# Full attention: exponentials of one key block on VectorE, one output bank, and GpSimd for the chunk split and the last normalisation

## The chip, the cores and the metric

The kernel runs on one core of a Trainium2 chip. The metric is the device time of one execution in microseconds (us); each engine of the core (TensorE, ScalarE, VectorE, GpSimd, and SyncE, which issues transfers) runs its own instruction list and waits on semaphores.

## The reference

The input x is 4 sequences of 2048 tokens with 256 features in float32. Cut to its core:

```python
x = layernorm(x + causal_attention(x))        # 16 heads of 16 features, output projection
q, k, v = split(x @ W_qkv + b_qkv)            # 16 heads again
attn = softmax(q k^T / sqrt(16)) v            # full attention: no mask
gate = softmax(x @ W_gate + b_gate)           # 8 experts, the top 2 weighted by their gate
moe = sum_e combine[e] * (x @ W_experts[e] + b_experts[e])
out = layernorm(x + attn + moe)
```

## The kernel before

The program runs in stages: projections and a bound of the scores for the first layer, causal attention (`attend(k, 1, weights)`), a middle stage (output projection, layer norm, experts, projections of the second layer), and full attention (`attend(k, 2)`). The change is in `attend`, and what it moves is on the path of `layer == 2` alone.

Full attention works in 16 rounds (4 sequences x 4 groups of 4 heads). A round holds 4 query tiles of 512 tokens (`QT`, `t`) and 16 key blocks of 128 tokens (`kb`). A pair of tile and block is a quad, numbered n = 0 to 63 in `quads`; a quad has two units of two heads each. Below, one tile's 16 quads are called a lap, and the place of a quad is its position in its lap.

For each unit TensorE makes two score matmuls (`scores`, L917, queries and keys stacked on 49 rows) into one of three score buffers of two PSUM banks each (`NSC = 3`). ScalarE takes the exponential of the unit, 128 x 1024, into one of 8 buffers `prob` (L1005). TensorE multiplies the four heads' `prob` by the values (`values`, L934) and sums over the key blocks of the lap in PSUM bank 6 or 7, by `t % 2`. The order on TensorE is written out in `step(n)`: for each unit of quad n it waits for the exponential (`probs_ready`) and issues the scores three units ahead; then comes one of four transposes of the tile before, if it is due (`o_turn`, L943, in places 2 to 5), and then the values of quad n. There is no other order: a wait holds all that stands behind it on its engine.

When a lap ends, VectorE copies the output bank to SBUF (`copy_out`, L1072, `o_copied`), TensorE transposes it back into the same bank, and VectorE normalises it (`normalise`: a reciprocal L1038, a product L1042, and the sum into the residual `tok` L1047, `o_read`).

Queries and keys arrive as chunks: q of 512 queries, k of 512 keys, so 8 chunks in a round. SyncE loads a chunk into one of four buffers `raw_heads`; VectorE splits it into its high and low parts with two passes over 113 x 1024 (`split_raw`, L1029 and L1031) as soon as the scores that read the old contents are done (`freed`, `split_at`).

In the last round of a sequence VectorE also makes the layer norm's statistics of each tile (`last_norm`: L1055, L1059), GpSimd takes the root (L886, L888), VectorE applies it (L1063), and GpSimd stores the rows (L891). In the first layer GpSimd masks the exponentials on the diagonal (L875).

Of the kernel before, what the change touches and what calls it, by code (L numbers as in the profile page):

```python
# [39 lines left out]
P = 128  # L40
# [3 lines left out]
G = 4  # L44
# [29 lines left out]

def at(r, per, c):

    return (r + 1) * per + c
# [7 lines left out]
def product(k, out, x, xs, w, ws, x_moves=False):  # L85
# [7 lines left out]
    return last  # L93

# [14 lines left out]
class Build:  # L109


    def __init__(self, nc, ctx, args, out):
# [8 lines left out]
        self.raw = self.sb("raw_heads", [P, NRAW, G // 2, QT], F32)  # L121
        self.raw_loaded = {l: {(x, c): self.sem(f"{x}_loaded{c}_{l}") for x in "qk" for c in range(NT)} for l in (1, 2)}
# [544 lines left out]
def attend(k, layer, weights=None):  # L667
# [22 lines left out]
    quads = causal_order() if causal else [(t, kb) for t in range(NT) for kb in range(NKB)]  # L690
# [3 lines left out]
    units = [(n, pairs) for n, (t, kb) in enumerate(quads)  # L694
# [21 lines left out]
    freed = {("q", c): last_quad[c] for c in range(NT)} | {("k", c): last_of_chunk[c] for c in range(NT)}  # L716
    needed = {("q", c): first_quad[c] for c in range(NT)} | {("k", c): first_of_chunk[c] for c in range(NT)}
    chunks = sorted(freed, key=lambda x: (freed[x], needed[x]))
# [13 lines left out]
    assert NX == 2 * NRAW and all(split_at[x] + 6 < NQ + needed[x] for x in chunks)  # L732
# [13 lines left out]
    with ExitStack() as ctx:  # L746
# [13 lines left out]
        mask_due = sem("mask_due")  # L760
# [10 lines left out]
        if layer == 2:  # L771
# [7 lines left out]
            o_n = sb("o_n", [P, 2, SUB, G, DK], F32)  # L779
            stored = sem("out_stored")  # L780
# [21 lines left out]
        OSTEPS = 3 if layer == 2 else 2  # L802

        with nc.Block() as block:

            @block.sync
            def _(sp):
# [17 lines left out]
                def load_round(last, piece=None):  # L825
# [9 lines left out]
                    for _, what, n in sorted(events):  # L835
                        if what == 0:

                            alone(sp, k)
                            sp.wait_ge(pv_done, at(last, NQ, last_of_chunk[n] + 1))
                            load_v(sp, r, n)  # L840
                        elif what == 1:
# [4 lines left out]
                            else:  # L846
                                sp.wait_ge(ready[chunks[n + NRAW]], at(last, 2, 2))
                            load_raw(sp, r, chunks[n])
# [11 lines left out]
            if causal:  # L860
                @block.gpsimd
                def _(pool):
                    pool.sem_inc(masked, masks_to[-1])
                    with rounds(k, mybir.EngineType.Pool, R) as r:
                        for u, (n, pairs) in enumerate(units):
                            if edge[n]:

                                pool.wait_ge(probs_ready, at(r, NU, u + 1))
                                pool.sem_inc(mask_due, 1)
# [8 lines left out]
            if layer == 2:  # L878
                @block.gpsimd
                def _(pool):  # L880
                    pool.sem_inc(rstd_ready, 2 * NT)
                    out_f = k.out.rearrange("b (n p) d -> p (b n) d", p=P)
                    with rounds(k, mybir.EngineType.Pool, B) as b:
                        for t in range(NT):
                            pool.wait_ge(ln_step, at(b, 8 * NT, 8 * t + 8))
                            nc.gpsimd.tensor_tensor(var[:, :], mv[:, :, 1], k.eps[:, :], ALU.add).then_inc(rstd_ready, 1)  # L886
                            pool.wait_ge(rstd_ready, at(b, 2 * NT, 2 * t + 1))
                            nc.gpsimd.tensor_tensor(rstd[:, :], var[:, :], k.mhalf[:, :], ALU.pow).then_inc(rstd_ready, 1)  # L888
                            pool.wait_ge(normed, at(b, SUB * NT, SUB * (t + 1)))
                            rows = bass.ds(b * NKB + t * SUB, SUB)  # L890
                            pool.dma_start(out_f[:, rows, :], k.tok[:, rows, :]).then_inc(stored, 16)  # L891
# [3 lines left out]
            def _(pe):  # L895
# [26 lines left out]
                def values(r, n):  # L922
                    t, kb = quads[n]
                    w0 = off(t, kb)
                    if n == first_quad[t]:

                        pe.wait_ge(o_read, at(r, OSTEPS * NT, OSTEPS * (t - 1)))
                    if n == first_of_chunk[kb // SUB]:
                        pe.wait_ge(v_loaded[kb // SUB], at(r, 16, 16))
                    if edge[n]:  # L930
                        pe.wait_ge(masked, at(r, masks_to[-1], masks_to[n]))
                    for j in range(G):
# [690 lines left out]
```

## Time and profile before

| what | value |
|---|---|
| time, median of 3 runs | 3821.51 us (3821.37 to 3824.12) |
| time of the profiled execution | 3827.93 us |
| span of its trace | 3826.3 us |
| mean granted clock of TensorE | 0.986 |
| busy, share of the span: TensorE / weight loads / VectorE / ScalarE / GpSimd | 96% / 39% / 35% / 82% / 9% |
| exponentials, all of L1005 | 3200, 2887.5 us busy |

A row that groups instructions gives their count, the time in which the engine was busy with them, and the mean duration of one in ns. Instructions of one engine overlap in the pipeline, so a mean can be longer than the spacing of starts: the pace is the busy time divided by the count. Busy time of TensorE comes from modelled ends of matmuls; the starts say more. A float32 matmul shows as two records: the 8 value matmuls of a quad are 4 heads.

### The profile page before, as it was taken

What the parts mean: (1) busy time and instruction counts of PE and PEld (TensorE: products, weight loads), DVE (VectorE), ACT (ScalarE), POOL (GpSimd) and SP (SyncE); (2) the same over time, 40 slices, a digit from 0 to 9 for tenths busy, and PEclk for the clock granted to TensorE, in tenths of its full rate; (3) what the DMA queues carried; (4) which work ended last, traced back from release to release, by engine and by line L of the source; (5) the groups of instructions that cost most, each with busy time, mean ns of one, the idle gap of its engine ahead of it and who ended that gap; (6) DMA issues with size and microseconds to landing.
All of it is one profiled execution on the core that took longest, in us unless ns stands there. A gap on an engine that the chain in (4) does not pass through costs nothing. (4 is left out here: it accounts for less than half of the span.)

```text
span 3826.3 us, 73754 instructions
## 1 busy us (share of the span) xinstructions
PE 3673.5 (96%) x24512; PEld 1492.6 (39%) x24512; DVE 1321.8 (35%) x2726; ACT 3144.0 (82%) x3643; POOL 354.1 (9%) x532
## 2 busy tenths in 40 slices
PE   7889999999999899999889999999999999999998
PEld 6623333333333778787722222222222222222222
DVE  2233343433332677777622212222221222221222
ACT  5689999999998122222189999999999999999998
POOL 3212222222221000000000000000000000000000
PEclk9989999999999899999989999999999999999999
DMA  5532222222221111111111111111111111111100
GB/s 192 185 87 66 62 71 66 61 59 61 59 61 28 51 51 58 51 62 47 44 46 47 36 31 34 48 36 36 38 38 36 36 40 36 44 30 38 36 20 23
DMA packets 164563, 205.77 MB, mean 54 GB/s; under 512 B 97032, under 2 KB 124176, under 8 KB 164112
## 3 DMA queue, kind: packets, MB, share of 16 engines
q1 hardware_dynamic: 161936, 193.05, 17.9%
q0 software_dynamic: 2304, 8.39, 0.7%
q8 instruction: 205, 3.36, 0.4%
q14 instruction: 118, 0.97, 0.1%
HBM read 140.50 MB, written 60.82 MB: 53 GB/s over the span
## 5 line engine op out<-in xcount | busy, mean ns | idle before, releaser
L1005 ACT ACTIVATE prob<-ps 128x1024 f32<-128x1024 f32 (+2 forms) x3200 | 2887.5, 1227 | 43.1 <-PE ps L917 41.4
L934 PE MATMUL ps<-prob,v_keys 128*17 128x512 f32 (+2 forms) x13312 | 1677.1, 576 | 24.6 <-POOL prob L875 21.1
L917 PE MATMUL ps<-q_stack,k_stack 49*128 49x512 f32 (+3 forms) x6656 | 1327.0, 459 | 52.8 <-DVE q_stack L1031 41.3
L917 PEld LDWEIGHTS ps<-q_stack,k_stack 49*128 49x128 f32 x6656 | 571.7, 184 | 1574.1 <-ACT prob L1005 1453.2
L1072 DVE COPY o_sb<-ps 128x512 f32<-128x512 f32 x128 | 88.4, 691 | 1242.2 <-PE ps L934 1197.7
L934 PEld LDWEIGHTS ps<-prob,v_keys 128*17 128x17 f32 x13312 | 220.8, 95 | 421.9 <-issue 323.6
L875 POOL TENSOR_SCALAR_AFFINE_SELECT prob<-prob 128x256 f32<-128x256 f32 (+1 forms) x384 | 228.5, 597 | 846.9 <-ACT prob L1005 846.1
L1038 DVE RECIPROCAL rs<-ps 128x16 f32<-128x16 f32 x128 | 32.9, 257 | 742.7 <-PE ps L943 742.7
L1530 DVE SCALAR_TENSOR_TENSOR x<-ps,comb,x 128x256 f32<-128x256 f32 x464 | 223.3, 481 | 34.9 <-PE ps L92 15.0
L92 PE MATMUL ps<-we_high,x1t_high 128*128 128x512 f32 x512 | 208.1, 407 | 9.4 <-DVE x L1530 7.5
L92 PE MATMUL ps<-we_low,x1t_high 128*128 128x512 f32 x512 | 202.6, 396 | 0.0
L1387 ACT ACTIVATE x1t_high<-ps 128x512 fp32r<-128x512 f32 x32 | 17.4, 595 | 217.5 <-PE ps L1272 217.5
L886 POOL TENSOR_TENSOR var_out<-mv_out,eps 128x4 f32<-128x4 f32 x16 | 3.0, 190 | 1905.9 <-DVE mv_out L1059 1905.9
L1031 DVE SCALAR_TENSOR_TENSOR q_stack<-raw_heads,stack,q_stack 113x1024 fp32r<-113x1024 f32 x128 | 166.6, 1301 | 4.6
L1031 DVE SCALAR_TENSOR_TENSOR k_stack<-raw_heads,stack,k_stack 113x1024 fp32r<-113x1024 f32 x128 | 165.4, 1292 | 5.2 <-DVE k_stack L1029 0.7
L92 PE MATMUL ps<-we_high,x1t_low 128*128 128x512 f32 x512 | 162.1, 398 | 0.0
L1029 DVE TENSOR_SCALAR k_stack<-raw_heads,stack 113x1024 fp32r<-113x1024 f32 x128 | 105.1, 821 | 107.4 <-PE ps L917 68.2
L943 PE MATMUL ps<-ident,o_sb 128*128 128x128 f32 x512 | 139.0, 314 | 1.7 <-DVE o_sb L1072 1.7
L1029 DVE TENSOR_SCALAR q_stack<-raw_heads,stack 113x1024 fp32r<-113x1024 f32 x128 | 105.6, 825 | 23.0 <-DMA raw_heads<-minus_shift 18.6
L1392 ACT ACTIVATE expd<-logit 128x32 f32<-128x32 f32 x16 | 3.7, 230 | 133.7 <-DVE logit L1480 133.7
L92 PEld LDWEIGHTS ps<-we_high,x1t_high 128*128 128x128 f32 x512 | 97.0, 189 | 41.1 <-DVE x L1530 11.2
L943 PEld LDWEIGHTS ps<-ident,o_sb 128*128 128x128 f32 x512 | 60.8, 139 | 120.0 <-issue 115.1
(123 smaller groups left out, 2145.0 us busy)
## 6 DMA issues: line engine op xcount, KB each, us to landing
raw_heads<-q_heads SPq DMA_DIRECT2D x768, 64.0 KB
raw_heads<-k_heads SPq DMA_DIRECT2D x768, 64.0 KB, 2.2
v_ones<-v SPq DMA_DIRECT2D x32, 544.0 KB, 3.0
v_keys<-v_ones SPq DMA_DIRECT2D x128, 136.0 KB, 2.4
q_heads<-head SPq DMA_DIRECT2D x32, 512.0 KB, 2.6
k_heads<-head SPq DMA_DIRECT2D x32, 512.0 KB, 2.6
xt_raw<-in_xt SPq DMA_DIRECT2D x16, 512.0 KB, 5.8
xr<-in_x SPq DMA_DIRECT2D x16, 512.0 KB, 3.5
```

The lines of the kernel that those rows point to most:

```text
L92: last = k.nc.tensor.matmul(out, held, moving, start=n == 0, stop=n == len(terms) - 1)
L875: nc.gpsimd.affine_select(part, part, steps, ALU.is_ge, 0.0, base=0, channel_multiplier=-1).then_inc(masked, 1)
L917: last = nc.tensor.matmul(ps[:, sc + e, columns(n, pairs, pair)], kst[rows, pair, kb * P:(kb + 1) * P], qst[rows, pair, t * QT + w0:(t + 1 ...
L934: last = nc.tensor.matmul(ps[32 * j:32 * j + VW, 6 + t % 2, w0:QT], vt[:, kb, j, :], prob[:, u % NPR, j % 2, columns(n, units[u][1], j // 2)],
L943: last = nc.tensor.transpose(ps[:, 6 + t % 2, p * P:(p + 1) * P], o_sb[:, t % 2, p * P:(p + 1) * P], k.ident[:, :])
L1005: nc.scalar.activation(to, of, ACT.Exp, scale=SCALE).then_inc(probs_ready, 1)
L1029: nc.vector.tensor_scalar(dst, raw[rows, slot[x], :, :], sign, one, ALU.mult, ALU.add).then_inc(ready[x], 1)
L1031: nc.vector.scalar_tensor_tensor(dst, raw[rows, slot[x], :, :], keep, dst.bitcast(F32), ALU.mult, ALU.add).then_inc(ready[x], 1)
L1038: nc.vector.reciprocal(rs[:, t % 2, :, :], o[:, :, :, DK]).then_inc(o_read, 1)
L1072: nc.vector.tensor_copy(o_sb[:, t % 2, :], ps[:, 6 + t % 2, :]).then_inc(o_copied, 1)
L1387: nc.scalar.activation(dst[:, c, :], ps[:, 6 + c, :], ACT.Copy).then_inc(then, 1)
L1530: nc.vector.scalar_tensor_tensor(dst, ps[:, (n // 2) % 4, (n % 2) * D:(n % 2 + 1) * D], comb[:, t % 2, s, e:e + 1], acc[:, s, :], ALU.mult ...
```

## The change

In full attention alone:

- Key block 3 (`OWN_KB`) of every lap, put at place 8, is taken from ScalarE. Its four heads' scores (`scores_of_own`) go one head at a time into PSUM bank 7, in places 7, 8, 14 and 15 of the lap before. VectorE scales and clamps each head's scores as it reads them (`own_powers`), then makes 2 to their power in SBUF, in two pairs of heads: two passes over 128 x 1024 for the whole part (`own_scale`), seven for the fraction's polynomial and the product (`own_fraction`).
- All tiles sum their output in bank 6 (`o_bank`); the transposes go to bank 7 (`turned_bank`). The first values of a lap wait for `copy_out` of the lap before, and the transposes also for the reads of the own scores.
- Chunks are split by GpSimd with three passes over 113 x 1024 (two with one input, one with two), not by VectorE with two. The turns that `split_at` kept clear of are no longer avoided in full attention.
- The last normalisation of rows is applied by GpSimd with two passes over 128 x 1024, each with two inputs; VectorE keeps the statistics (`last_stats`).
- VectorE's order in a lap is written out in `cycle`. Semaphore increments `pool_due` and `load_due` are added ahead of GpSimd passes and loads.

The diff, cut to its core:

```diff
+OWN_KB = 3
+OWN_PLACE = 8
+OWN_SCORES = (-9, -8, -2, -1)
...
+    def full_order():
+        kbs = [kb for kb in range(NKB) if kb != OWN_KB]
+        kbs.insert(OWN_PLACE, OWN_KB)
+        return [(t, kb) for t in range(NT) for kb in kbs]
...
-            if start - 2 <= n < end:
+            if causal and start - 2 <= n < end:
...
+        o_bank = lambda t: 6 + t % 2 if causal else 6
+        turned_bank = lambda t: 6 + t % 2 if causal else 7
...
+                    def split_raw(r, x, count, before):
+                        dst, of, sign, one, keep = parts_of(r, x)
+                        pool.wait_ge(raw_loaded[x], at(r, 16 * NXD[x[0]], 16 * NXD[x[0]]))
+                        pool.sem_inc(pool_due, 1)
+                        nc.gpsimd.tensor_scalar(dst, of, sign, one, ALU.mult, ALU.add).then_inc(ready[x], 1)
...
+                        nc.gpsimd.tensor_scalar(low[0:PAIR + ROWS + 1, :, :], of, keep, None, ALU.mult).then_inc(low_kept, 1)
...
+                        nc.gpsimd.tensor_tensor(dst, low[0:PAIR + ROWS + 1, :, :], dst.bitcast(F32), ALU.add).then_inc(ready[x], 1)
+                    def last_norm(b, t):
...
+                        nc.gpsimd.tensor_tensor(centred[:, :, :], rows, over(mv[:, :, 0]), ALU.subtract).then_inc(normed, 1)
...
+                        nc.gpsimd.tensor_tensor(rows, centred[:, :, :], over(rstd[:, :]), ALU.mult).then_inc(normed, 1)
...
+                    def group(r, b, last, final=False):
+                        for n in range(NQ + EARLY + 8):
+                            for j, x in enumerate(chunks):
+                                if n == split_at[x] and not final:
+                                    pool.wait_ge(scores_ready, at(r, NU, of_quad[freed[x]][-1] + 1))
...
+                                    split_raw(r + 1, x, j + 1, before)
+                            if last and n - 2 in turned_at:
+                                last_norm(b, turned_at.index(n - 2))
...
-                    if n == first_quad[t]:
+                    if n == first_quad[t] and causal:
                         pe.wait_ge(o_read, at(r, OSTEPS * NT, OSTEPS * (t - 1)))
+                    elif n == first_quad[t]:
+                        pe.wait_ge(o_copied, at(r, NT, t))
...
+                def scores_of_own(r, t, h):
+                    if h == 0:
+                        pe.wait_ge(ready["q", t], at(r, 2, 2))
+                        pe.wait_ge(ready["k", OWN_KB // SUB], at(r, 2, 2))
+                        pe.wait_ge(o_read, at(r, OSTEPS * NT, OSTEPS * (t - 1)))
+                    pe.wait_ge(own_read, at(r, G * NT, G * t + h))
+                    rows = slice(h % 2 * PAIR, h % 2 * PAIR + ROWS + 1)
+                    nc.tensor.matmul(ps[:, 7, :], kst[rows, h // 2, OWN_KB * P:(OWN_KB + 1) * P],
+                                     qst[rows, h // 2, t * QT:(t + 1) * QT], start=True, stop=True).then_inc(own_ready, 1)
...
+                    for round, t, h in own_scores[n]:
+                        if not (final and round):
+                            scores_of_own(r + round, t, h)
...
+                def own_powers(r, t, pair):
+                    for e in range(2):
+                        h = 2 * pair + e
+                        dve.wait_ge(own_ready, at(r, G * NT, G * t + h + 1))
+                        nc.vector.tensor_scalar(power[:, pair, e, :], ps[:, 7, :], SCALE * LOG2E, LEAST_POWER, ALU.mult,
+                                                ALU.max).then_inc(own_read, 1)
...
+                def own_scale(r, t, pair):
...
+                    step(1, nc.vector.tensor_scalar(whole[:, :, :], y, MAGIC, None, ALU.add))
+                    nc.vector.tensor_scalar(scale_bits[:, :, :], whole[:, :, :].bitcast(I32), 23, None,
+                                            ALU.logical_shift_left).then_inc(own_step, 1)
+                def own_fraction(r, t, pair):
...
+                    step(3, nc.vector.scalar_tensor_tensor(y, whole[:, :, :], MAGIC, y, ALU.subtract, ALU.subtract))
+                    step(4, nc.vector.tensor_scalar(whole[:, :, :], y, c[5], c[4], ALU.mult, ALU.add))
+                    step(5, nc.vector.tensor_tensor(whole[:, :, :], whole[:, :, :], y, ALU.mult))
+                    for n in (3, 2, 1):
+                        step(9 - n, nc.vector.scalar_tensor_tensor(whole[:, :, :], whole[:, :, :], c[n], y, ALU.add, ALU.mult))
+                    dve.wait_ge(pv_done, at(r, NQ, NKB * (t - 1) + OWN_PLACE + 1))
+                    nc.vector.scalar_tensor_tensor(own_prob[:, 2 * pair:2 * pair + 2, :], whole[:, :, :], c[0],
+                                                   scale_bits[:, :, :].bitcast(F32), ALU.add, ALU.mult).then_inc(own_done, 1)
+                def cycle(r, b, g, t, last, final):
+                    then = None if final and t == NT - 1 else (r + (t + 1) // NT, (t + 1) % NT)
+                    if then:
+                        own_powers(*then, 0)
+                        own_scale(*then, 0)
+                        own_fraction(*then, 0)
+                        own_powers(*then, 1)
+                        own_scale(*then, 1)
+                    copy_out(r, t)
+                    if then:
+                        own_fraction(*then, 1)
+                    normalise(r, b, g, t)
+                    if last:
+                        last_stats(r, b, t)
```

## Rows read from the trace of the kernel before

**Rows 1.** Busy time by stretch: start and end, length, each engine's busy us (instructions), granted clock, DMA.

```profile
2500.00:3000.00 500.00, 499.42 (x3345) 142.06 (x3345) 117.11 (x207) 500.00 (x547) 8.04 (x12) 1.00 0.15 39
```

**Rows 2.** The chain that ended last, full attention: start us, us, what.

```profile
3385.30 0.99 PE ps L934 x8
3387.14 0.98 PE ps L934 x8
...
3414.64 0.99 PE ps L934 x8
```

**Rows 3.** Timeline of TensorE's matmuls around a turn: start us, length us, instruction.

```profile
2497.40 0.73 PE L917 MATMUL ps<-q_stack,k_stack 49*128 49x512 f32 x4
...
2498.32 1.05 PE L934 MATMUL ps<-prob,v_keys 128*17 128x512 f32 x8
2499.30 0.73 PE L917 MATMUL ps<-q_stack,k_stack 49*128 49x512 f32 x4
...
2501.20 0.73 PE L917 MATMUL ps<-q_stack,k_stack 49*128 49x512 f32 x4
2501.86 1.05 PE L934 MATMUL ps<-prob,v_keys 128*17 128x512 f32 x8
2502.85 0.73 PE L917 MATMUL ps<-q_stack,k_stack 49*128 49x512 f32 x4
```

**Rows 4.** VectorE's groups from 2000 to 3700 us: count, busy us, mean ns, idle.

```profile
L1031 DVE SCALAR_TENSOR_TENSOR q_stack<-raw_heads,stack,q_stack 113x1024 fp32r<-113x1024 f32 x59 | 75.8, 1285 | 2.1
...
L1029 DVE TENSOR_SCALAR q_stack<-raw_heads,stack 113x1024 fp32r<-113x1024 f32 x59 | 47.6, 807 | 1.4 <-DVE tok L1063 0.8 <-PE ps L917 0.5
L1072 DVE COPY o_sb<-ps 128x512 f32<-128x512 f32 x58 | 40.1, 691 | 789.6 <-PE ps L934 789.6
L1042 DVE TENSOR_TENSOR o_n<-ps,rs 128x256 f32<-128x256 f32 x58 | 24.6, 424 | 2.0
L1047 DVE TENSOR_TENSOR tok<-o_n,tok 128x256 f32 x51 | 21.7, 425 | 10.8 <-DVE o_n L1042 8.9
L1038 DVE RECIPROCAL rs<-ps 128x16 f32<-128x16 f32 x58 | 14.9, 257 | 459.1 <-PE ps L943 459.1
L1055 DVE BATCH_NORM_STATS2 stats_out<-tok 128x6 f32 x32 | 11.2, 414 | 1.1
```

**Rows 5.** Timeline of the last tile's end, where nothing else runs.

```profile
3811.97 1.05 PE L934 MATMUL ps<-prob,v_keys 128*17 128x512 f32 x8 [0.86 <-ACT prob L1005]
3813.13 0.69 DVE L1072 COPY o_sb<-ps 128x512 f32<-128x512 f32 x1 [14.60 <-issue]
...
3813.88 0.66 PE L943 MATMUL ps<-ident,o_sb 128*128 128x128 f32 x4 [0.86 <-DVE o_sb L1072]
3814.57 0.26 DVE L1038 RECIPROCAL rs<-ps 128x16 f32<-128x16 f32 x1 [0.75 <-PE ps L943]
3814.86 0.42 DVE L1042 TENSOR_TENSOR o_n<-ps,rs 128x256 f32<-128x256 f32 x1
```

**Rows 6.** GpSimd's groups over the whole span, columns as in rows 4.

```profile
L490 POOL TENSOR_TENSOR xt_low<-xt_raw,xt_high 128x1024 fp32r<-128x1024 f32 x16 | 38.3, 2393 | 1.3
L488 POOL CAST xt_high<-xt_raw 128x1024 fp32r<-128x1024 f32 x16 | 16.6, 1038 | 0.0
```

**Rows 7.** Timeline of VectorE and GpSimd at two places of the causal attention.

```profile
255.89 1.73 DVE L1031 SCALAR_TENSOR_TENSOR k_stack<-raw_heads,stack,k_stack 113x1024 fp32r<-113x1024 f32 x1
255.90 0.64 POOL L875 TENSOR_SCALAR_AFFINE_SELECT prob<-prob 128x512 f32<-128x512 f32 x1 [3.52 <-ACT prob L1005]
...
263.79 1.28 DVE L1031 SCALAR_TENSOR_TENSOR q_stack<-raw_heads,stack,q_stack 113x1024 fp32r<-113x1024 f32 x1
263.94 1.40 POOL L875 TENSOR_SCALAR_AFFINE_SELECT prob<-prob 128x256 f32<-128x256 f32 x1 [2.13 <-ACT prob L1005]
265.00 0.90 DVE L1029 TENSOR_SCALAR k_stack<-raw_heads,stack 113x1024 fp32r<-113x1024 f32 x1
```

**Rows 8.** Busy time by stretch at the start of the full attention, columns as in rows 1.

```profile
1911.50:1935.00 23.50, 15.19 (x58) 4.12 (x58) 8.30 (x8) 12.06 (x14) 0.00 (x0) 0.50 0.24 58
```

More of the change, by code:

```diff
@@ L731, in attend @@
     assert causal or max(split_at.values()) < NQ + EARLY
-    assert NX == 2 * NRAW and all(split_at[x] + 6 < NQ + needed[x] for x in chunks)
+    assert NX == 2 * NRAW and all(split_at[x] + 4 < NQ + needed[x] for x in chunks)
     early = EARLY_SLOTS[layer]
@@ L802, in attend, with parts_of @@
         OSTEPS = 3 if layer == 2 else 2
+        o_bank = lambda t: 6 + t % 2 if causal else 6
+        turned_bank = lambda t: 6 + t % 2 if causal else 7
+        def parts_of(r, x):
+            kind, c = x
+            rows = slice(0, PAIR + ROWS + 1)
+            dst = (qst if kind == "q" else kst)[rows, :, c * QT:(c + 1) * QT]
+            sign, one, keep = (k.stack[rows, int(kind == "k"), n:n + 1] for n in range(3))
+            return dst, raw[rows, slot[x], :, :], sign, one, keep
         with nc.Block() as block:
@@ L892, in _ @@
+                    batch(B - 1, True)
                     pool.wait_ge(stored, 16 * N_BLOCKS)
@@ L966, in step @@
                     values(r, n)
+                if not causal:
+                    pe.sem_inc(own_ready, G * NT)
                 for u in range(NSC):
                     scores(0, 0, u)
+                if not causal:
+                    for h in range(G):
+                        scores_of_own(0, 0, h)
                 for n in range(EARLY):
@@ L1121, in _, with causal_rounds, batch @@
-                batch(B - 1, 0, True)
+                def causal_rounds():
+                    for x in chunks:
+                        dve.sem_inc(ready[x], 2)
+                    for x in ("k", 0), ("q", 0):
+                        split_raw(0, x)
+                    done = len(weights.pieces())
+                    for r in range(done):
+                        group(r, r // NG, r % NG, r, first=r == 0)
+                    def batch(b, final):
+                        with rounds(k, mybir.EngineType.DVE, NG - 1) as g:
+                            group(b * NG + g, b, g)
+                        group(b * NG + (NG - 1), b, NG - 1, None, final)
+                    with rounds(k, mybir.EngineType.DVE, B - 1 - done // NG) as i:
+                        batch(i + done // NG, False)
+                    batch(B - 1, True)
@@ new lines, in full_rounds, with batch @@
+                def full_rounds():
+                    for x, n in ((ln_step, 8 * NT), (own_read, G * NT), (own_step, 2 * PASSES * NT), (own_done, 2 * NT)):
+                        dve.sem_inc(x, n)
+                    for pair in range(2):
+                        own_powers(0, 0, pair)
+                    for pair in range(2):
+                        own_scale(0, 0, pair)
+                        own_fraction(0, 0, pair)
+                    def batch(b, final):
+                        with rounds(k, mybir.EngineType.DVE, NG - 1) as g:
+                            for t in range(NT):
+                                cycle(b * NG + g, b, g, t, False, False)
+                        for t in range(NT):
+                            cycle(b * NG + (NG - 1), b, NG - 1, t, True, final)
+                    with rounds(k, mybir.EngineType.DVE, B - 1) as b:
+                        batch(b, False)
+                    batch(B - 1, True)
```

176 lines of the change are left out of this document (110 added, 66 removed).

## The prediction

> **What bounds the kernel now.** I read the busy time by stretch first, then the chain that ended last, then TensorE's timeline of one tile turn. In 500 us of the full attention ScalarE is busy for all 500.00 us with 547 exponentials, 0.914 us each; VectorE is busy for 117 us and GpSimd for 8 [rows 1]. The chain shows the lap: one query tile (16 key blocks, 32 exponentials) takes 3414.64 - 3385.30 = 29.34 us, at 1.84 us a block away from the tile's edge [rows 2]. There are 16 rounds of 4 laps, so 64 laps hold 1878 us of the span; the change touches nothing outside them but shared semaphores.
>
> ScalarE is not far ahead of TensorE. Just after a turn TensorE runs at its own pace, and one reads its cost there: from one block's scores to the next 1.65 us (0.66 for two pairs of scores, so 0.33 a pair, then 0.99 for eight value matmuls); with a transpose 1.90, so a transpose adds 0.26 [rows 3]. TensorE's own lap is now 12 x 1.65 + 4 x 1.90 = 27.4 us. So 29.3 can't fall below what TensorE needs after the change, however much ScalarE loses.
>
> **ScalarE.** Its lap loses 2 of 32 exponentials: 30 x 0.914 = 27.4 us. That is 1.8 us a lap, at most 117 us in all.
>
> **TensorE.** Fifteen blocks at 1.65 are 24.75; the own block has values alone, 0.99; four transposes 1.04; four own scores, each alone and behind a score on the same rows, so I price each as a pair, 0.33, together 1.32 (at the least the 0.26 that a transpose adds, 0.3 us less a lap). Sum 28.1 us. TensorE replaces ScalarE as the floor.
>
> **The lap's edge.** With one output bank, the first values of a tile wait for copy_out of the tile before, and in VectorE's order copy_out stands behind the read of the last own score (issued at place 15) and the two passes of own_scale. Count from that score's start. TensorE would come to the next tile's values after 0.33 + 0.99 + 0.66 = 1.98 us. VectorE starts to read after about 0.45 (a score pair lasts 0.40 [rows 3]), reads for 0.69 (the PSUM copy of 512), makes two passes of 0.81 (L1029, 1024 in SBUF) and copies for 0.69 [rows 4]; the hand-overs are 0.03 within VectorE and 0.06 to TensorE [rows 5]. Together 3.6 us. TensorE stands still for 1.6 us, where the two banks of before hid the copy. Lap 28.1 + 1.6 = 29.7 us: no gain is left, before GpSimd is looked at. Queued behind the waiting values are the next scores, so ScalarE starves too once its three score buffers are used.
>
> **VectorE's lap.** Reads 4 x 0.69; each pair three one-input passes of 0.81, one two-input pass of about 1.23 (L1047's 0.425 plus 768 more elements at L1031's rate) and five passes of 1.285: 10.1, twice; copy 0.69, normalise 0.26 + 0.42 + 0.42 [rows 4]. Sum 24.7 us, with 0.03 between instructions 25.4. It fits in 29.7, but with little slack: from the copy's end, seven passes of own_fraction end at 8.7, normalise is held by the fourth transpose until 9.5 and ends at 10.7; the first own score comes at 12.5 and is read at 13, the second by 15; own_scale and own_fraction run to 25.4, just after the third score (24.6); the fourth is read at 27.4. So there are about 3.5 us of slack before place 7 and half a us from place 8 to the edge.
>
> **GpSimd's passes collide with these.** The splits move to GpSimd: eight chunks a round, three passes each. Their prices by the nearest rows: a one-input pass of 1024 elements 1.04 (the cast), a two-input pass 2.39; so 1.04 + 1.04 + 2.39 = 4.47 a chunk [rows 6], 36 us of a round's 117, which GpSimd has. For the first pass (two per-partition scalars) the ends are 1.04 and 2.39; I take the cast, the same shape with one input.
>
> The first attention shows what happens when both engines want SBUF. At 255.9 VectorE's L1031 starts with a GpSimd select of 0.64 and takes 1.73 in place of 1.285: it loses 0.44, the select less 0.2. At 263.9 a GpSimd select of 256 elements, shorter than the 0.64 of 512, comes 0.15 after an L1031 starts and lasts 1.40: it finishes 0.27 after L1031 does, and the L1029 behind that takes 0.90 in place of 0.81 [rows 4, 7]. So one waits for the other, and GpSimd gets in between two VectorE passes. I price a GpSimd pass at its time less 0.2 for VectorE: 0.84 + 0.84 + 2.19 = 3.87 a chunk, where VectorE runs on SBUF (about 80% of its lap; its PSUM reads are taken as free). The other bound is that GpSimd gets in only when VectorE reads PSUM or idles, some 6.5 us a lap against a mean need of 9: then laps grow by about 2.5 us.
>
> The Trainium skill (SBUF — State Buffer, Who interferes with whom) calls the port pair that GpSimd shares with VectorE an exclusive lock: a VectorE instruction in a two-port mode or with two SBUF inputs, and a GpSimd one that reads SBUF, block each other for the whole instruction. The rows agree in direction; by the page's price, the whole pass, a chunk costs 4.47 and 120 chunks up to 72 us more than my sum, an estimate of 4277.
>
> Where the chunks fall: a q chunk is freed when the scores of its tile's last block are done, in place 14; k0, k1, k2 in places 1, 5, 10 of the fourth lap, and k3 and q3 together in its place 14.
>
> Laps 1 to 3 of a round: the q split starts near 24.2, its first pass gets in at 25.4 behind own_fraction, its second runs under the reads, and its third, 2.19, stands in front of own_scale and so of the copy: 29.7 + 2.2 = 31.9 us.
>
> Lap 4: k0 and k1 fall in own_fraction and normalise. 8.7 + 3.87 + 3.87 + 1.2 makes 17.6; 1.1 of it overlaps PSUM reads, so normalise ends at 16.5, and the first own score, which waits for it in TensorE's queue with all values behind it, starts 4 us late. Reads of two scores to 19.1, own_scale to 20.8; own_fraction 8.5 with k2 and k3 (3.87 each) to 36.9 (less a short hidden part); two reads with the score between to 38.95; q3's third pass to 41.0; own_scale and copy to 43.4 us.
>
> **The sum.** A round is 3 x 31.9 + 43.4 = 139.1 against 4 x 29.34 = 117.4: +21.7, for 15 rounds (the last splits nothing) +326. Sixteen laps normalise rows on GpSimd: two two-input passes over 1024, 2 x 2.19 less 0.7 of slack, +59; the statistics that stay on VectorE (at least 4 x 0.41 [rows 4]) are hidden in the slack before place 7. At the start two chunks at 4.47 in place of 2.1, and VectorE's 23 us for the first own block with place 8 some 14 us away: +10, partly hidden by loads. At the end two wide passes, at most 4.8: +3. My passes with constants in place of pointers may be 0.06 cheaper each (L1047's fixed part against L1031's): 1 us a round, -16. Together +382 on the profiled execution's 3827.9 us (span 3826.3), 4210; that run lies 6.4 above the median 3821.5, so 4204, rounded to **4205 us**. I leave the clock out: between 1911.5 and 1935, where TensorE waited for the first chunks, it was granted 0.50, the 1.2 GHz level [rows 8], and lap 4's waits of 4 and 8 us may bring that back; up to 3 us a round, 45 in all, is a bound for the range.
>
> **Rivals.** (a) The ports hardly matter: polynomial passes and splits overlap. For it: many selects in the first attention are undisturbed; against it the two collisions above. Then the edge decides: 64 x (29.7 - 29.34) + 13 = +36, and with cheaper passes and own scores it lies between -0.1 and +0.4 a lap: 3825 to 3865 us, likeliest 3855. (b) Faster: the edge stall does not bind, because TensorE reaches the edge late anyway or VectorE has read the fourth score early. The lap is then TensorE's 28.1: 64 x 1.24 - 13 = -66, 3755 us. The point that decides is a stall under 1.2 us; I have 1.6. If TensorE too were hidden and ScalarE alone set the lap, the whole 117 us would come: 3705 us; against it stand the 1.65 and 0.33 of TensorE. The Trainium skill (Perfetto Trace Analysis, Identifying the Most-Contended Engine) takes ScalarE's occupancy at its face but not TensorE's matmul busy share, and by that ScalarE at 100% is the engine to relieve: this last case. (c) GpSimd gets in only in VectorE's gaps: 60 laps x 2.5 + 36 = 4005 to 4010. (d) The two-scalar pass costs 2.39 and the clock falls: 120 x 1.35 x 0.8 + 45 = +175, 4380.
>
> **How the numbers follow.** Alternating ports as summed, between (c) and the sum with the clock and the whole-pass price: 72%, own range 4000 to 4330. (a) 13%, (b) 8% (3% of it ScalarE alone), (d) 7%. The likeliest gives 4205. Range 3845 to 4330: outside lie (b), (d) and the cheap half of (a), under 20%. This kernel's runs tell 0.2% (7.6 us) from no change. Faster 8%, from (b); same 4%, from (a)'s low end; slower 88%.
>
> **What would show it.** Lap: 31 to 32 us three times, then over 40 with ScalarE's exponentials apart. Edge: values of place 0 waiting on copy_out by 1.6 us or more. Ports: polynomial passes with means well over 1.285 and 0.81, GpSimd passes well over 1.04 and 2.39. Lap 4: the first own score late behind normalise. I am wrong if VectorE's passes keep their means while GpSimd splits, if ScalarE stays near 100%, or if TensorE's lap goes under 28.

## The result and the profile after

The changed kernel takes 4251.7 us (median of 4 runs, 4249.8 to 4255.4) against 3822.8 us for the kernel before (4 runs): ratio 1.112, 95% interval 1.110 to 1.114. The prediction was 4205 in a range of 3845 to 4330. The total hides two terms that missed in opposite directions; the experiments take them apart.

The busy time by stretch, in the kernel after (columns as in [rows 1]):

```profile
2500.00:3000.00 500.00, 426.66 (x2689) 118.80 (x2685) 409.64 (x384) 384.80 (x412) 230.20 (x96) 0.89 0.12 31
```

Against [rows 1], ScalarE fell from 500.00 to 384.80 us, VectorE rose from 117.11 to 409.64 and GpSimd from 8.04 to 230.20, yet only 412 exponentials were made in place of 547. No engine is full: what sets the lap is now a wait. The granted clock fell from 1.00 to 0.89. The waits of the full attention say on whom (2100 to 4100 us of the kernel after; us in total, times, longest):

```profile
ACT prob L1148 <- PE ps L1027: 434.0, 194, 9.7
...
PE ps L1053 <- DVE o_sb L1201: 174.5, 55, 4.2
...
PEld ps L1066 <- DVE power L1251: 155.4, 79, 8.8
...
PE ps L1066 <- DVE power L1251: 99.3, 28, 8.4
```

ScalarE starves for scores; TensorE waits 55 times, once at nearly every lap edge, for copy_out (L1201), and for VectorE's reads of the own scores (L1251). VectorE is late because its passes are long. Its groups and GpSimd's in the same stretch:

```profile
L1279 DVE SCALAR_TENSOR_TENSOR whole<-whole,power 128x1024 f32<-128x1024 f32 x335 | 485.8, 1450 | 11.5
L957 POOL TENSOR_SCALAR low_rows<-raw_heads,stack 113x1024 f32<-113x1024 f32 x111 | 369.3, 3327 | 0.0
L1282 DVE SCALAR_TENSOR_TENSOR own_prob<-whole,scale_bits 128x1024 f32<-128x1024 f32 x111 | 182.8, 1647 | 6.2
...
L1267 DVE TENSOR_SCALAR scale_bits<-whole 128x1024 int32<-128x1024 int32 x111 | 166.4, 1499 | 3.8
...
L960 POOL TENSOR_TENSOR q_stack<-low_rows,q_stack 113x1024 fp32r<-113x1024 f32 x56 | 148.2, 2646 | 4.7
...
L1266 DVE TENSOR_SCALAR whole<-power 128x1024 f32<-128x1024 f32 x111 | 135.7, 1222 | 14.1
L953 POOL TENSOR_SCALAR k_stack<-raw_heads,stack 113x1024 fp32r<-113x1024 f32 x55 | 107.8, 1960 | 66.5 <-PE ps L1027 65.3
```

The two passes of own_scale, L1266 and L1267, take 1.22 and 1.50 us on average where the shortest of each takes 0.69. One lap edge, in the timeline of the kernel after:

```profile
3022.44 3.80 POOL L957 TENSOR_SCALAR low_rows<-raw_heads,stack 113x1024 f32<-113x1024 f32 x1
...
3024.18 0.50 PE L1066 MATMUL ps<-q_stack,k_stack 49*128 49x512 f32 x1 [0.99 <-DVE power L1251]
...
3025.53 1.26 DVE L1266 TENSOR_SCALAR whole<-power 128x1024 f32<-128x1024 f32 x1
...
3025.59 0.73 PE L1027 MATMUL ps<-q_stack,k_stack 49*128 49x512 f32 x4
...
3026.32 2.66 POOL L960 TENSOR_TENSOR q_stack<-low_rows,q_stack 113x1024 fp32r<-113x1024 f32 x1
3026.82 2.71 DVE L1267 TENSOR_SCALAR scale_bits<-whole 128x1024 int32<-128x1024 int32 x1
...
3029.45 0.68 DVE L1201 COPY o_sb<-ps 128x512 f32<-128x512 f32 x1
...
3030.19 1.06 PE L1053 MATMUL ps<-prob,v_keys 128*17 128x512 f32 x4 [3.87 <-DVE o_sb L1201]
```

GpSimd's second split pass (L957) ends during the first pass of own_scale, its third (L960) gets in before the second, and that one (L1267) lasts 2.71 us: it ends 0.55 after GpSimd's. Only then comes copy_out, and TensorE's values start 6.0 us after the last own score's start (3030.19 less 3024.18). What follows is in the busy time by stretch:

```profile
3024.00:3029.60 5.60, 2.15 (x13) 0.61 (x13) 4.85 (x5) 3.29 (x4) 4.90 (x2) 1.00 0.00 0
3029.60:3036.42 6.82, 6.23 (x25) 1.49 (x25) 6.65 (x7) 2.10 (x3) 0.00 (x0) 0.50 0.21 60
```

The edge shown lies in a round whose rows are normalised. In the other rounds the wait for copy_out is 4.1 us behind tiles 1 and 2 (medians of 12 edges each), 2.0 behind tile 0 and 1.6 behind tile 3. After 5.6 us in which TensorE was busy for 2.15, it is granted 0.50, the 1.2 GHz level, for 6.8 us, and the matmuls of the next two places run at half pace. From 1990 to 4220 us the records hold 63 such stretches, 433 us together; in the kernel before there were none between 1990 us and the last tile's end.

In the fourth lap of a round k chunks fall into own_fraction. A part of one such lap, in the last round of a sequence, in the timeline of the kernel after:

```profile
3080.45 0.49 PE L1066 MATMUL ps<-q_stack,k_stack 49*128 49x512 f32 x1
...
3087.01 2.00 POOL L972 TENSOR_TENSOR centred<-tok,mv_out 128x1024 f32<-128x1024 f32 x1
...
3087.29 2.27 DVE L1276 TENSOR_SCALAR whole<-power 128x1024 f32<-128x1024 f32 x1
...
3089.19 2.12 POOL L976 TENSOR_TENSOR tok<-centred,rstd_out 128x1024 f32 x1 [0.18 <-POOL centred L972]
...
3089.59 2.80 DVE L1277 TENSOR_TENSOR whole<-whole,power 128x1024 f32<-128x1024 f32 x1
...
3092.43 8.37 DVE L1279 SCALAR_TENSOR_TENSOR whole<-whole,power 128x1024 f32<-128x1024 f32 x3
...
3094.08 2.84 POOL L957 TENSOR_SCALAR low_rows<-raw_heads,stack 113x1024 f32<-113x1024 f32 x1
...
3097.00 2.71 POOL L960 TENSOR_TENSOR k_stack<-low_rows,k_stack 113x1024 fp32r<-113x1024 f32 x1
...
3103.59 0.79 PE L1066 MATMUL ps<-q_stack,k_stack 49*128 49x512 f32 x1 [8.45 <-DVE power L1251]
```

Five passes that take 0.69, 1.22 and three times 1.22 us alone last 2.27, 2.80 and 8.37 beside GpSimd's: the first two beside the passes that normalise rows, the other three beside a split. The read of the third own score stands behind them on VectorE, and the fourth own score (3103.59) waits 8.45 us for it; in the rounds that do not normalise this wait is 5.7 us (median of 12). The first own score (3080.45) waits for nothing in the fourth lap, here or in any other round.

The laps, from one copy of an output bank to the next, run between these copies (the first of the kernel before, then the first and the last after; the last of before is in [rows 5]):

```profile
1963.86 0.69 DVE L1072 COPY o_sb<-ps 128x512 f32<-128x512 f32 x1 [14.14 <-PE ps L934]
```

```profile
1990.04 0.67 DVE L1201 COPY o_sb<-ps 128x512 f32<-128x512 f32 x1
...
4234.29 0.69 DVE L1201 COPY o_sb<-ps 128x512 f32<-128x512 f32 x1 [15.39 <-PE ps L1053]
```

The first copy is 26 us later. The 63 laps between take 2244.3 us against 1849.3 (3813.13 less 1963.86), 395 more. The rest of the span, to 4249.6, adds 2. That is the whole 423 us between the spans. Medians of the laps that end with tiles 0 to 3: 33.2, 34.0, 34.0, 39.0 us, 140.2 a round; before 29.2 to 29.4 each.

### The profile page after: what moved, and what is told of

It reads as the page before. It is cut to its first block, busy times and chain, and to the rows that moved or that the text cites. A ratio compares the mean times of both kernels' runs of the same rounds, so it can differ in the third digit from the quotient of the medians.

```text
span 4249.6 us, 77232 instructions
## 1 busy us (share of the span) xinstructions
PE 3768.4 (89%) x24512; PEld 1509.1 (36%) x24512; DVE 2791.8 (66%) x3814; ACT 3063.4 (72%) x3515; POOL 1393.9 (33%) x948
## 4 chain that ended last, share of the span: by engine, by line
PE 34%; DVE 14%; issue 6%; POOL 1%; DVEq 0%; DMA 0%; SPq 0%; ACT 0%; ACTq 0%; POOLq 0%
PE ps L1053 19%; PE ps L1027 12%; DVE whole L1279 4%; DVE whole L1266 3%; DVE power L1251 2%; PE ps L1066 2%; PE ps L1078 2%; DVE whole L1277 1%; DVE o_sb L1201 1%; DVE power L1275 1%; DVE whole L1276 1%; POOL low_rows L957 1%; POOL k_stack L960 0%; POOL q_stack L960 0%; DVE scale_bits L1267 0%
## 5 line engine op out<-in xcount | busy, mean ns | idle before, releaser
L1148 ACT ACTIVATE prob<-ps 128x1024 f32<-128x1024 f32 (+1 forms) x3072 | 2807.0, 1064 | 547.5 <-PE ps L1027 544.8
L1053 PE MATMUL ps<-prob,v_keys 128*17 128x512 f32 (+3 forms) x12800 | 1696.8, 603 | 216.4 <-DVE o_sb L1201 191.5
L1279 DVE SCALAR_TENSOR_TENSOR whole<-whole,power 128x1024 f32<-128x1024 f32 x384 | 557.1, 1451 | 13.2
L957 POOL TENSOR_SCALAR low_rows<-raw_heads,stack 113x1024 f32<-113x1024 f32 x128 | 427.2, 3337 | 0.0
L953 POOL TENSOR_SCALAR q_stack<-raw_heads,stack 113x1024 fp32r<-113x1024 f32 x64 | 91.0, 1421 | 1008.7 <-PE ps L1027 940.3
L1251 DVE TENSOR_SCALAR power<-ps 128x512 f32<-128x512 f32 x256 | 176.7, 690 | 323.0 <-PE ps L1066 309.3
L1201 DVE COPY o_sb<-ps 128x512 f32<-128x512 f32 x128 | 87.6, 684 | 374.7 <-PE ps L1053 374.7
L1066 PE MATMUL ps<-q_stack,k_stack 49*128 49x512 f32 x256 | 117.1, 457 | 116.8 <-DVE power L1251 116.8
L1282 DVE SCALAR_TENSOR_TENSOR own_prob<-whole,scale_bits 128x1024 f32<-128x1024 f32 x128 | 208.7, 1630 | 7.1
L1277 DVE TENSOR_TENSOR whole<-whole,power 128x1024 f32<-128x1024 f32 x128 | 198.4, 1550 | 4.4
L1267 DVE TENSOR_SCALAR scale_bits<-whole 128x1024 int32<-128x1024 int32 x128 | 186.7, 1458 | 4.4
L1275 DVE SCALAR_TENSOR_TENSOR power<-whole,power 128x1024 f32<-128x1024 f32 x128 | 176.1, 1375 | 0.0
```

The source lines that it names most:

```text
L957: nc.gpsimd.tensor_scalar(low[0:PAIR + ROWS + 1, :, :], of, keep, None, ALU.mult).then_inc(low_kept, 1)
L1053: last = nc.tensor.matmul(ps[32 * j:32 * j + VW, o_bank(t), w0:QT], vt[:, kb, j, :], p, start=n == first_quad[t], stop=n == last_quad[t])
L1148: nc.scalar.activation(to, of, ACT.Exp, scale=SCALE).then_inc(probs_ready, 1)
L1251: nc.vector.tensor_scalar(power[:, pair, e, :], ps[:, 7, :], SCALE * LOG2E, LEAST_POWER, ALU.mult, ALU.max).then_inc(own_read, 1)
L1275: step(3, nc.vector.scalar_tensor_tensor(y, whole[:, :, :], MAGIC, y, ALU.subtract, ALU.subtract))
L1277: step(5, nc.vector.tensor_tensor(whole[:, :, :], whole[:, :, :], y, ALU.mult))
```

## Experiments

Each edit is made to the changed kernel, and each ratio is to the kernel before. Laps are medians for tiles 0 to 3, as above.

**Splits made small.** GpSimd keeps its instructions and waits, but after the first round each split pass covers 8 of 512 columns, so the later chunks' data are not the reference's.

```diff
-                                    split_raw(r + 1, x, j + 1, before)
+                                    split_raw(r + 1, x, j + 1, before, 8)
```

> GpSimd's three split passes take 8 of 512 columns in every round after the first, so the chunks of later rounds keep the first round's queries and keys; waits and order stay. Collision theory (the passes of GpSimd and VectorE exclude each other, and that is most of the loss): laps fall from 33 to 39 us to 28.1 + 1.4 at the edge = 29.5, rows that are normalised still collide in 16 laps; 3850 to 3890 us. Rival, edge and clock (the wait for copy_out makes TensorE's clock fall at every lap, GpSimd matters little): about 31 us a lap, 3960 to 4000. Rival, VectorE's own 24 us of passes set the lap: over 4150.

Measured: 3891.5 us, ratio 1.018 (1.017 to 1.020); laps 29.75, 29.66, 29.66, 29.74. VectorE's groups (2100 to 3850 us), then TensorE's wait at the edge:

```profile
L1280 DVE SCALAR_TENSOR_TENSOR whole<-whole,power 128x1024 f32<-128x1024 f32 x351 | 430.0, 1225 | 12.1
...
L1268 DVE TENSOR_SCALAR scale_bits<-whole 128x1024 int32<-128x1024 int32 x117 | 81.6, 697 | 4.0
```

```profile
PE ps L1054 <- DVE o_sb L1202: 76.7, 59, 1.4
```

With GpSimd's passes short, VectorE's last 1.225 and 0.70 us, TensorE waits 1.3 us at an edge (76.7 by 59), and the lap is the 29.7 predicted for the edge alone. (Its two parts each miss by 0.3 us: the wait was summed as 1.6, and TensorE's own lap as 28.1 where 28.4 is left.) So 360 of the 429 us come with the length of GpSimd's passes.

**The copy first.** copy_out moves ahead of own_scale of the second pair.

```diff
-                        own_scale(*then, 1)
                     copy_out(r, t)
                     if then:
+                        own_scale(*then, 1)
                         own_fraction(*then, 1)
```

> copy_out moves ahead of the second own_scale in VectorE's order; nothing else changes. Collision theory: TensorE's wait at the edge shrinks from 4 us to under 1, but the blocked passes stay on VectorE's lap: laps 30 to 31 three times and 37 once, 4030 to 4130 us. Edge and clock: the whole loss of the first three laps goes, 3900 to 3980. VectorE's sum alone: its lap is as long as before, 4200 to 4250.

Measured: 4157.6 us, 1.088 (1.086 to 1.090); laps 35.8, 29.1, 29.1, 41.2. Its waits:

```profile
PE ps L1066 <- DVE tok L1181: 149.5, 51, 7.8
...
PE ps L1053 <- DVE o_sb L1201: 7.1, 35, 0.3
```

The edge wait is gone, and tiles 1 and 2 are faster than before the change. In the two laps into which the k chunks and the first splits of the next round fall, the wait moves to normalise (L1181), for which the first own score waits, and those laps grow by 2 to 3 us. The order at the edge is worth 5 us in two laps of four; the collisions themselves stay, and for that the total missed its expectation.

**The second pass in another form.** GpSimd's L957 gets a second operation that adds nothing.

```diff
-nc.gpsimd.tensor_scalar(low[0:PAIR + ROWS + 1, :, :], of, keep, None, ALU.mult)
+nc.gpsimd.tensor_scalar(low[0:PAIR + ROWS + 1, :, :], of, keep, 0.0, ALU.mult, ALU.add)
```

> GpSimd's second split pass, one multiplication by a per-partition scalar, which takes at least 2.84 us, gets a second operation that adds the constant 0, the form of the first pass, which takes 1.19; results are the same. If the form of the instruction is what makes it long, it falls to about 1.2 and, by the collision theory, 1.65 us leave the path at each edge and 6 us in the fourth lap: 15 rounds x 11 = 165, 4060 to 4110 us. Edge and clock theory: the edge alone gains, 4 x 1.65 a round, 4130 to 4160. If the length has another cause: 4250.

Measured: 4236.0 us (4219 to 4243), 1.109 (1.107 to 1.111): at most 16 us, where some 165 were expected. GpSimd and VectorE (2100 to 4100 us):

```profile
L957 POOL TENSOR_SCALAR low_rows<-raw_heads,stack 113x1024 f32<-113x1024 f32 x112 | 178.3, 1592 | 0.0
...
L1266 DVE TENSOR_SCALAR whole<-power 128x1024 f32<-128x1024 f32 x113 | 166.5, 1473 | 14.3
```

The pass fell from 3.33 to 1.59 us on average, its shortest from 2.84 to 1.11: the form made it long. But an edge still waits 2.4 us on average (136.9 us in 56 waits, against 174.5 in 55), because the third pass now meets L1266 (1.47 us against 1.22), the fourth lap is 41.1 against 39.0, and the clock is at 0.50 for 451 us of the span, against 433 in the changed kernel. Behind tiles 1 and 2 the wait itself fell from 4.1 to 2.9 us, but there the stretch at 0.50 behind it grew from 3.4 to 6.8 us, and the lap between these two edges takes 34.0 us as before. So the time wasn't in the length of that pass alone.

**The splits back on VectorE.** From the second round VectorE splits with its two passes of before, GpSimd only normalises, and the own block stays.

```diff
                     normalise(r, b, g, t)
+                    if not final:
+                        if t < NT - 1:
+                            next_chunk(r, "q", t)
...
+                        if t == NT - 1:
+                            for x in (("k", 2), ("k", 3), ("q", 3)):
+                                next_chunk(r, *x)
```

> VectorE splits the chunks again with its two passes, placed behind normalise (k1 behind the first own_fraction), from the second round on; GpSimd only normalises rows. Collision theory: no chunk collides; VectorE has 24 us of passes and 4.2 of splits in a lap of about 29.7, the fourth lap a few us more: 3860 to 3930 us. Rival, VectorE's work sets the lap: the splits are added in full, 4000 or more.

Measured: 4024.2 us, 1.054 (1.052 to 1.056); laps 33.95, 29.66, 29.66, 32.4. L1279's counterpart lasts 1.225 us, and the two laps without k splits are edge-only laps again. The others miss upward, and the total lies where the expectation put the rival, VectorE's work: in the lap of tile 0 TensorE's scores wait 2.3 us for a k chunk that VectorE splits behind normalise (L1162, 32.4 us in 14 waits), and in the lap of tile 3 the first own score waits 1.1 us for a split (16.0 us in 14 waits). With a whole block VectorE has no room for the k chunks there. Who splits matters, but VectorE is no free place either.

**TensorE kept busy at the edge.** Twelve score matmuls into bank 7, which nothing reads, are issued ahead of the wait for copy_out.

```diff
+                        pe.wait_ge(own_read, at(r, G * NT, G * (t + 1)))
+                        for h in range(12):
+                            nc.tensor.matmul(ps[:, 7, :], kst[0:ROWS + 1, 0, 0:P], qst[0:ROWS + 1, 0, t * QT:(t + 1) * QT], start=True, stop=True)
                         pe.wait_ge(o_copied, at(r, NT, t))
```

> The changed kernel with 12 extra score matmuls ahead of TensorE's wait for copy_out, into PSUM bank 7 after all four own scores are read; their products are used by nothing. They fill about 4 us (12 x 0.33) of a wait that lasts about 4 us, so they lengthen nothing by themselves. If the halved clock after the wait is the term that the sum left out, places 0 and 1 run at their full pace again (1.65 and 1.90 in place of 3.4 and 3.2): 2 to 3 us a lap, 4080 to 4140 us. Rival: the first places of a lap are covered by ScalarE's and VectorE's work, so a faster start gains nothing: 4240 to 4260.

Measured: 4272.0 us (4245 to 4279), 1.115 (1.111 to 1.119). Nothing was gained in all, but the clock was hardly kept up either: it was at 0.50 for 386 us where the changed kernel has 433, as a wait for the own score's read ahead of the added matmuls and one for the copy behind them remain. One group of laps tells more. In 11 of the 16 laps that end with tile 1 the clock stayed at 1.00. There the first values start 0.7 us later behind the last own score than in the changed kernel (4.7 us against 4.0), and still the lap takes 33.3 us against 34.0. So about 1.4 us went with the one stretch of 3.4 us at 0.50 that the changed kernel has there. The total of the run doesn't decide on the clock.

**A longer wait without GpSimd.** So the clock was tried the other way: the small splits again, with 1 or 3 more copies of the output bank, into a tile that nothing reads, ahead of copy_out (0.68 us each, from PSUM).

```diff
+                        dve.wait_ge(pv_done, at(r, NQ, last_quad[t] + 1))
+                        for x in range(3):
+                            nc.vector.tensor_copy(late[:, x, :], ps[:, o_bank(t), :])
                     copy_out(r, t)
```

> The small splits again (GpSimd's three split passes over 8 of 512 columns after the first round, so chunk data are not the reference's), with one more copy of the output bank, into a tile that nothing reads, in front of copy_out: it reads PSUM, takes 0.69 us and meets nothing of GpSimd. TensorE's wait at the edge grows from about 1.6 to 2.3 us. Theory A (a longer wait at the edge also brings the halved clock, which costs more than the wait itself) and theory B (a wait costs what it lasts) agree here as long as the clock does not fall: lap 29.7 + 0.7 = 30.4 us, 3891 + 46 = 3937 us. If the clock falls already at 2.3 us of wait, A gives 31.5 to 32.5 a lap and 4010 to 4070 us.

> The same with three such copies: 2.16 us more at the edge, so that TensorE waits about 3.8 us, as in the changed kernel, but with no pass that GpSimd holds up. Theory B (a wait costs what it lasts): lap 29.7 + 2.2 = 31.9 us, 3891 + 138 = 4029 us, granted clock at 1.00 around the edge. Theory A (the wait brings the halved clock at the next two places, 1.5 to 2.8 us more a lap): lap 33.4 to 34.7 us, near the changed kernel's 33 to 34 for its laps 1 to 3, 4125 to 4210 us, with 0.50 granted in the stretch behind the edge.

Measured: one copy 4007.8 us, 1.049 (1.047 to 1.051), laps 31.8; three copies 4156.3 us, 1.087 (1.085 to 1.089), laps 34.1 in all four tiles. One edge with three copies, TensorE's timeline and then the stretch behind it:

```profile
3014.41 0.73 PE L1029 MATMUL ps<-q_stack,k_stack 49*128 49x512 f32 x4
3018.22 1.91 PE L1055 MATMUL ps<-prob,v_keys 128*17 128x512 f32 x8 [3.08 <-DVE o_sb L1203]
3020.06 1.22 PE L1029 MATMUL ps<-q_stack,k_stack 49*128 49x512 f32 x4
3021.21 0.47 PE L1080 MATMUL ps<-ident,o_sb 128*128 128x128 f32 x1
3021.61 1.91 PE L1055 MATMUL ps<-prob,v_keys 128*17 128x512 f32 x8
```

```profile
3018.00:3023.00 5.00, 4.78 (x21) 0.99 (x21) 4.86 (x6) 1.94 (x2) 1.76 (x3) 0.50 0.00 0
```

Eight value matmuls take 1.91 us in place of 1.05. Three copies last 2.05 us and cost 34.1 - 29.7 = 4.4 a lap; one copy lasts 0.68 and costs 2.1. The rest, 2.4 and 1.4 us, is the clock. With one copy the laps fall into steps: 30.3 where the clock stays up (29.7 + 0.68; 23 of 63 laps), 31.8 and 33.2 where it falls for one or two of its shortest stretches of 3.4 us (25 and 15 laps), so each costs some 1.45 us. Theory A holds wherever the clock falls: there a wait costs more than it lasts. No pass is held up here by a split of full width, so this is the edge wait alone.

That gives a price for the changed kernel. At half pace half of TensorE's busy time is lost, and no more than that; half of its time busy at 0.50 is 1.4 us a lap with one copy (measured 1.4), 2.75 with three (measured 2.4), and 2.6 in the changed kernel (335 us in 64 laps). The clock thus took about 150 to 168 us of its 429; this is worked out. It was measured by its absence only in the 11 laps of the run with TensorE kept busy.

**GpSimd's part alone.** The own block is left to ScalarE and both output banks come back; GpSimd splits and normalises.

```diff
-    own = [not causal and kb == OWN_KB for _, kb in quads]
+    own = [False for _ in quads]
...
-        o_bank = lambda t: 6 + t % 2 if causal else 6
-        turned_bank = lambda t: 6 + t % 2 if causal else 7
+        o_bank = turned_bank = lambda t: 6 + t % 2
```

> No own block and two output banks as before; GpSimd splits the chunks and normalises rows. Collision theory: VectorE has little to do, so GpSimd's passes run beside idle time, all 32 exponentials stay on ScalarE and laps stay at 29.3; the longer start (the first eight splits on GpSimd) gives some 25 us: 3835 to 3860. Rival: GpSimd's splits are late for TensorE on their own: laps over 30, 3880 or more.

Measured: 3846.8 us, 1.006 (1.005 to 1.008); laps 29.43, 29.23, 29.33, 29.34, those of before. GpSimd (2100 to 3700 us) and the busy time by stretch:

```profile
L955 POOL TENSOR_SCALAR low_rows<-raw_heads,stack 113x1024 f32<-113x1024 f32 x108 | 306.9, 2842 | 0.0
L958 POOL TENSOR_TENSOR k_stack<-low_rows,k_stack 113x1024 fp32r<-113x1024 f32 x54 | 128.4, 2377 | 4.5
...
L951 POOL TENSOR_SCALAR k_stack<-raw_heads,stack 113x1024 fp32r<-113x1024 f32 x55 | 66.0, 1199 | 40.4 <-PE ps L1025 40.2
```

```profile
2500.00:3000.00 500.00, 499.54 (x3344) 142.05 (x3342) 45.98 (x116) 500.00 (x547) 251.94 (x128) 1.00 0.14 37
```

The same passes, with VectorE's SBUF work gone, cost no lap anything; only the start is later, by 15 us. This part alone costs 24 us, and the own block with the small splits 69. At least 336 of the 429 us come only when both are there.

**Small splits and the copy first.** The first two edits together.

> Split passes over 8 of 512 columns after the first round (later rounds keep the first round's queries and keys) and copy_out ahead of own_scale. With neither collisions nor the edge wait TensorE's own lap is left: 28.1 + 0.3, so 28.4 against 29.7 with small splits alone: 60 x 1.3 = 80 us less than those 3891, 3800 to 3825 us. If VectorE's sum binds (24 us of passes plus its waits for scores): no change, 3880 to 3895.

Measured: 3836.1 us, 1.003 (1.002 to 1.004); laps 28.71, 28.52, 28.57, 28.66. That is above the 3800 to 3825 expected. Without edge wait and collisions a lap saves 0.7 us; the laps that normalise, at about 30 us, take back over half of that, so the 63 laps save 19 (1830.0 against 1849.3), and the first copy is 26 us later. TensorE's own lap, summed as 28.1, is at most 28.5.

**Half a block.** A version meant to be faster: VectorE takes two of the four heads of block 3, at place 3; it copies the output bank, then splits; GpSimd only normalises. ScalarE has 6 buffers in place of 8.

```diff
-OWN_PLACE = 8
-OWN_SCORES = (-9, -8, -2, -1)
+OWN_PLACE = 3
+OWN_SCORES = (-9, -8)
...
+    AFTER_COPY = [[("q", 0)], [("q", 1)], [("q", 2), ("k", 0)], [("k", 2), ("k", 3), ("q", 3)]]
...
                     copy_out(r, t)
...
+                    if not final:
+                        for x in AFTER_COPY[t]:
+                            next_chunk(r, *x)
                     normalise(r, b, g, t)
```

> A version built from what was learned: VectorE takes the own block for two of four heads only (one pair, seven passes less a lap), at place 3; it copies the output first and splits the chunks itself in the time that this leaves it; GpSimd only normalises rows. 31 exponentials a lap are left to ScalarE, 28.0 us; TensorE needs 24.75 + 1.32 + 0.66 + 1.04 = 27.8 and about 0.3 at the edge. Both theories of the loss: laps 28.1 to 28.6, 3745 to 3790 us. If VectorE's polynomial work as such costs the time: over 3900.

Measured: 3817.2 us (10 runs, 3814 to 3822), 0.998 (0.997 to 0.999); laps 29.02, 28.84, 28.95, 28.93. The busy time by stretch:

```profile
2500.00:3000.00 500.00, 498.19 (x3381) 144.38 (x3381) 301.22 (x379) 492.57 (x535) 24.14 (x20) 1.00 0.14 39
```

It is faster than the kernel before, but by 0.2% only, where 3745 to 3790 us were expected. A lap gains 0.4 us, 22 over the 63 laps (1827.1 against 1849.3), and the first copy is 10 us later. With 31 exponentials a lap ScalarE is still busy for 492.57 us of 500. The expectation counted 28.0 us for them; they take 31 x 492.57 / 535 = 28.5, and the 0.4 us that ScalarE waits in a lap makes 28.9.

## Why the prediction was right, and where it was not

**The direction and the floors held.** TensorE's lap is at most 28.5 us (28.1 predicted), the edge alone makes 29.7 (29.7), and with the small splits VectorE's sum of 25.4 doesn't bind. So the 1.8 us that ScalarE loses never arrive as time.

**The ports held in kind.** VectorE's seven groups on SBUF last 328 us longer than at the means of the small splits, for 111 chunks in the stretch: 3.0 us a chunk. The sum had 3.87 at 80%, 3.1. Its composition was off. The second split pass was priced by the cast at 1.04 [rows 6] and takes 2.84, so a chunk is 1.20 + 2.84 + 2.37 = 6.4 us, not 4.47. That a dearer chunk cost VectorE no more than was summed is luck. Beside VectorE's passes a chunk's own passes take 7.6 us, so GpSimd loses 1.2 us itself, and a quarter of the 7.6 falls on PSUM reads and idle time of VectorE; why the rest costs no more stays open. The Trainium skill (SBUF — State Buffer, Who interferes with whom) has the two engines block each other for the whole instruction; the trace agrees in direction, with 2.71 us for a pass of 0.69 under GpSimd's 2.66, but VectorE's loss a chunk, 3.0, was half of 6.4.

**The clock was the term left out**, at "up to 3 us a round, 45 in all", as a bound, and for the fourth lap's waits alone. It falls at nearly every edge, behind edge waits of 1.6 to 4.2 us (in the fourth lap the 5.7 us of the fourth own score come on top), and takes some 150 to 168 us by the reckoning above. What failed is the step from [rows 8] to a price: those rows showed that a wait brings 0.50, and the sum already had a wait of 3.8 us in every lap.

**The fourth lap was priced too high, and one of its two waits did not come.** The sum had the first own score start 4 us late behind normalise. It does not wait at all: normalise ends 13.9 us after the copy, where the sum had 16.5, and TensorE itself reaches place 7 only at 14.7, where the sum had 12.5. The other wait, of the fourth own score for the read of the third, came with 5.7 us (8.45 in normalising rounds) where the prediction had 8. In time, 43.4 us were predicted without the clock; 39.0 were measured with it, 35.4 when half of TensorE's time at 0.50 is taken off lap by lap. Laps 1 to 3, predicted at 31.9, are by the same reckoning 30.1, 32.3 and 32.3. A round comes to about 130 without the clock, where 139.1 was predicted, and to 140.2 with it. The two misses, some 9 us a round down and 10 up, nearly cancel. It is by this luck that the time came so near; the mechanism was right in kind and not in its parts.

**Edge.** Predicted 1.6 + 2.2 = 3.8 us of wait; the edge shown waits 3.87, but the 55 edges together wait 3.2 on average (174.5 / 55), for only those behind tiles 1 and 2 wait 4.1. The wait ahead of it, 0.99 us of the fourth own score for the read of the third, wasn't foreseen. It comes in normalising rounds alone, where passes of VectorE ahead of that read are held up.

**Small terms.** The start cost 26 us, not 10: 15 with GpSimd's part alone. The end cost 2 (3). The normalising passes take 1.9 us each (L972, L976), not 2.39. Beyond 15 rounds at 22.8 more, 53 of the 395 us are left for the normalising laps and the last round, against 59. The transposes stand in places 1 to 4 of a lap, in both kernels, not in 2 to 5 as the description of the kernel before has it, which only gives normalise one place more.

**The rivals.** (a), ports without effect, is refuted by the small splits: 360 us go with the passes. (b), faster, needed an edge stall under 1.2 us; alone it is 1.3, with the splits 1.6 to 4.2. The Trainium skill's choice of ScalarE (Perfetto Trace Analysis, Identifying the Most-Contended Engine) points to the engine that was indeed full before; the runs find no more than 0.8 us a lap behind it (29.3 less 28.5), as TensorE comes next. (c), GpSimd in gaps only, contradicts the blocked passes. (d), a dear pass and the clock, came true in part: the dear pass was the second, not the two-scalar one, and making it cheap gave at most 16 us; the clock falls as (d) has it.

## What to carry to other kernels

A wait on TensorE is priced with the clock behind it: here 2.05 us more at every edge cost 4.4. Two changes that cost little each alone (VectorE given SBUF work, 69 us with the small splits; GpSimd given SBUF work, 24 us) are priced together, at the place where one's pass stands in front of the other's handover; order the handover first. When an engine at 100% is relieved, sum the next engine's lap before anything else: here it was 0.8 us away.

## What the runs showed of the hardware

GpSimd's tensor_scalar with one operation took 2.84 us for 113x1024 (L957); with a second operation that adds 0.0 the shortest took 1.11, about as long as the two-scalar L953 (1.20). The one-operation pass over only 8 columns of each half took 0.31 us at the shortest in the small splits, and 0.63 on average beside VectorE. The VectorE pass that started at 3026.82 under GpSimd's ended 0.55 us after it, where alone it takes 0.69 in all. In the changed kernel the granted clock is at 0.50 in stretches of 3.4, 6.8 and up to 17 us, one at nearly every lap edge, each behind waits of TensorE. With edge waits of 1.3 us (small splits) it fell once in 63 laps, with 1.9 us (one late copy) in 40 of them; and the longer wait did not always bring the longer stretch (3.4 us behind waits of 4.1, 6.8 behind 2.9 in the second pass's other form).
